# The square roots of the first FFN head's scores move from GpSimd to ScalarE

### Which function is being tuned?

```python
def _route(xf, router_w, correction_bias):          # 64 experts, 8 groups of 8
    scores = jax.nn.sigmoid(xf @ router_w.T)
    sfc = scores + correction_bias[None, :]
    group_scores = top_k(sfc.reshape(T, G, E // G), 2).sum(-1)
    masked = jnp.where(expert_in_best_4_groups, sfc, 0.0)
    _, tidx = jax.lax.top_k(masked, K)               # 8 experts a row
    tw = jnp.take_along_axis(scores, tidx, axis=1)
    tw = tw / (tw.sum(-1, keepdims=True) + 1e-20)
    return (tidx, tw * SCALE)
...
acc + c[:, None] * (jnp.square(relu(xf @ wu)) @ wd)  # for each expert
```

### What was edited?

GpSimd's three refinement steps and VectorE's guess for them go. Once the last exponential of attention is issued, ScalarE waits for the row gains, then takes the square root of the scores and its square. VectorE multiplies the gains, scaled by -0.5, into the mask of chosen experts, and then makes one refinement step: with g = sqrt(score) from ScalarE, the result is (g * g * root - 3) * (-0.5 * gain * mask * g). The shares' transposes and their copy are issued after attention's last products and outputs instead of ahead of them. The rows of the head are normalised on VectorE after step 116 instead of after step 115, and the second half of them is transposed one step later.

```diff
-AMONG_STEPS = HeadPlan(var=115, rows=(116, 116), turn=(117, 117), logits=(118, 118, 118, 118), score=118, route=119,
-                       every=0.3, store=128)
+AMONG_STEPS = HeadPlan(var=115, rows=(117, 117), turn=(117, 118), logits=(118, 118, 118, 118), score=118, route=119,
+                       every=0.3, root=128, store=129)
...
-        pe.wait_ge(self.rc_ready, 1)
+        pe.wait_ge(self.rc_ready, QH if self.spare else 1)
...
-        if self.spare:
-            return
         yield at.root
         a.wait_ge(self.c_ready, 1)
+        if self.spare:
+            nc.scalar.activation(t.guess, score, ACT.Sqrt).then_inc(self.root_ready, 1)
+            a.wait_ge(self.root_ready, 1)
+            nc.scalar.activation(t.fix, t.guess, ACT.Square).then_inc(self.root_ready, 1)
+            return
...
-        yield at.route
-        pool.wait_ge(self.guess_ready, 1)
-        refine_root(nc.gpsimd, Chain(pool, self.root_ready), t.guess, t.root, t.fix)
-
-    def spare_shares(self, v, ch, more):
+
+    def token_gains(self, v, ch):
+
         nc, t = self.m.nc, self.t
-        tt, ts = nc.vector.tensor_tensor, nc.vector.tensor_scalar
         total, gain, fix = t.wsum[:, 0, :], t.wsum[:, 1, :], t.top[:, :, 0]
-        ch.link(ts(total, total, 1.0 / ROUTE_SCALE, None, ALU.mult))
+        ch.link(nc.vector.tensor_scalar(total, total, 1.0 / ROUTE_SCALE, None, ALU.mult))
         ch.link(root_guess(self.m, ch, gain, total))
         refine_root(nc.vector, ch, gain, total, fix)
-        v.wait_ge(self.root_ready, 4 * ROOT_STEPS)
-        ch.link(tt(t.sfc, t.guess, t.struck, ALU.mult))
-        by_quarter = gain.rearrange("p (a k) -> p a k", a=QH).unsqueeze(3).broadcast_to([P, QH, QT, E_ALL])
-        tt(t.rc.rearrange("p k a e -> p a k e"), t.sfc.rearrange("p (a k) e -> p a k e", a=QH), by_quarter,
-           ALU.mult).then_inc(self.rc_ready, 1)
+        ch.link(nc.vector.tensor_scalar(gain, gain, -0.5, None, ALU.mult))
+        nc.vector.tensor_tensor(t.sfc, t.struck, gain.unsqueeze(2).broadcast_to([P, HT, E_ALL]),
+                                ALU.mult).then_inc(self.c_ready, 1)
+
+    def spare_shares(self, v, ch):
+
+        nc, t = self.m.nc, self.t
+        v.wait_ge(self.c_ready, 1)
+        v.wait_ge(self.root_ready, 1)
+        ch.add(nc.vector.tensor_tensor(t.sfc, t.sfc, t.guess, ALU.mult))
+        v.wait_ge(self.root_ready, 2)
+        ch.link(nc.vector.tensor_tensor(t.fix, t.fix, t.root, ALU.mult))
+        for q in range(QH):
+            cols = slice(QT * q, QT * (q + 1))
+            nc.vector.scalar_tensor_tensor(out=t.rc[:, :, q, :], in0=t.fix[:, cols, :], scalar=-3.0, in1=t.sfc[:, cols, :],
+                                           op0=ALU.add, op1=ALU.mult).then_inc(self.rc_ready, 1)
...
             ch.link(ts(t.root, score, 1.0, 1e30, ALU.add, ALU.min))
-            ch.add(nc.vector.reciprocal(score, t.root))
+            ch.link(nc.vector.reciprocal(score, t.root))
             yield more()
-            root_guess(self.m, ch, t.guess, t.root).then_inc(self.guess_ready, 1)
-            yield more()
-            ch.sync()
...
         if self.spare:
-            self.spare_shares(v, ch, more)
+            self.token_gains(v, ch)
+            yield at.root
+            self.spare_shares(v, ch)
             yield at.store
```

More of the change, by code:

```diff
@@ L333, in __init__ @@
         self.route, self.c_ready, self.root_ready = sem("route"), sem("c_ready"), sem("root_ready")
-        self.guess_ready = sem("guess_ready")
         self.rc_ready, self.rcT_done, self.rcT_ready = sem("rc_ready"), sem("rcT_done"), sem("rcT_ready")
```

### Where does the old version spend its time?

One profiled execution on the slowest core, in us unless ns is written; L12 is line 12 of the kernel. 1 busy time (PEld: TensorE's weight loads), 2 busy tenths in 40 slices (PEclk: granted clock), 3 DMA queues, 4 the chain that ended last, 5 costly groups with the idle time before them and its releaser, 6 DMA issues. The chain is left out here.

```text
span 1089.9 us, 21275 instructions
## 1 busy us (share of the span) xinstructions
PE 946.0 (87%) x7613; PEld 555.7 (51%) x7613; DVE 843.6 (77%) x2120; ACT 673.5 (62%) x1038; POOL 518.7 (48%) x554
## 2 busy tenths in 40 slices
PE   3899999999999998959899999664777258999998
PEld 1323333333333332427677888433556247778886
DVE  7789999999899999776985555596776788975553
ACT  5226666666566665636678888585233137788886
POOL 4401201110111010606799999407563037899997
PEclk9869999999999999979999999896899579999999
DMA  4850332142223500015566577000000046776973
GB/s 104 237 161 17 103 78 56 43 128 61 48 79 84 99 3 2 2 53 159 148 186 172 174 193 175 20 1 0 0 0 1 3 111 156 184 186 153 216 194 97
DMA packets 80614, 105.93 MB, mean 97 GB/s; under 512 B 18252, under 2 KB 41602, under 8 KB 80514
## 3 DMA queue, kind: packets, MB, share of 16 engines
q1 hardware_dynamic: 78631, 102.43, 36.5%
q10 hardware_dynamic: 1883, 2.21, 0.7%
HBM read 95.84 MB, written 8.52 MB: 96 GB/s over the span
## 5 line engine op out<-in xcount | busy, mean ns | idle before, releaser
L724 POOL TENSOR_TENSOR f_act_low<-f_act,f_act_high 128x512 fp32r<-128x512 f32 x272 | 353.0, 1314 | 125.1 <-ACT f_act_high L700 117.3
L1633 DVE CUSTOM_DVE_ANT_0 at_rows<-at_rows,at_table_max 128x512 f32<-128x512 f32 x512 | 342.7, 717 | 39.0 <-PE at_rows L1411 29.5
L1580 ACT ACTIVATE at_prob<-at_cols 128x1024 f32<-128x1024 f32 x256 | 248.1, 1021 | 160.4 <-PE at_cols L1452 160.2
L739 DVE SCALAR_TENSOR_TENSOR f_gated<-f_hid,f_cw 128x512 f32<-128x512 f32 x256 | 173.9, 687 | 114.6 <-ACT f_act L705 87.4
L705 ACT ACTIVATE f_act<-f_gated 128x512 f32<-128x512 f32 x272 | 171.6, 631 | 100.6 <-DVE f_gated L739 79.1
L700 ACT CAST f_act_high<-f_act 128x512 fp32r<-128x512 f32 x272 | 164.7, 606 | 0.0
L1464 PE MATMUL at_pv<-at_prob,at_v_stack 128*32 128x512 f32 x1024 | 138.8, 615 | 0.0
L1452 PE MATMUL at_cols<-at_table_cols,flip_sum 64*64 64x512 f16 x2048 | 137.2, 380 | 0.0
L1411 PE MATMUL at_rows<-at_k_stack,at_q_stack 48*64 48x512 bf16 x1024 | 117.8, 404 | 7.0 <-DVE at_maxima L1633 5.9
L671 PE MATMUL f_acc<-f_act_high,wd_high 128*128 128x512 f32 x272 | 108.9, 400 | 9.0 <-POOL f_act_low L724 8.8
L671 PE MATMUL f_acc<-f_act_low,wd_high 128*128 128x512 f32 x272 | 106.3, 391 | 0.0
(11 more groups left out here) (333 smaller groups left out, 1366.3 us busy)
## 6 DMA issues: line engine op xcount, KB each, us to landing
f_cw<-f_c_rows SPq DMA_DIRECT2D x256, 256.0 KB, 4.5
at_table_cols<-bias_rows SPq DMA_DIRECT2D x64, 124.0 KB, 4.4
at_table_max<-bias_rows SPq DMA_DIRECT2D x12, 480.0 KB, 4.8
at_q_stack<-q_parts SPq DMA_DIRECT2D x32, 96.0 KB, 2.4
at_k_stack<-k_parts SPq DMA_DIRECT2D x24, 96.0 KB, 3.5
at_raw_weights<-in_L_ffn_up_w_dram SPq DMA_DIRECT2D x8, 256.0 KB, 4.4
at_raw_weights<-in_L_ffn_down_w_dram SPq DMA_DIRECT2D x8, 256.0 KB, 5.7
at_table_max<-bias_rows ACTq DMA_DIRECT2D x4, 480.0 KB, 6.8
```

What stands on the lines that cost most here:

```text
L724: nc.gpsimd.tensor_tensor(act_l[:, n % PART_SLOTS, :], act[:, n % ACT_SLOTS, :], act_h[:, n % PART_SLOTS, :].bitcast(F32), ALU.subtract).t ...
L739: ins = nc.vector.scalar_tensor_tensor(out=gated[:, n % GATE_SLOTS, :], in0=hid[:, n % HID_SLOTS, :], scalar=0.0, in1=cw[:, k % C_SLOTS, u ...
L1580: act(prob[:, S % 2, 2 * hp:2 * hp + 2, :], s2[:, hp, :, :], ACT.Exp).then_inc(exp_done, 1)
L1633: nc.vector.tensor_tensor_reduce(out=slot, in0=slot, in1=t_max[:, 2 * p.hp + j, c:c + BANK][:, ::-1], scale=1.0, scalar=-3.0e38, op0=ALU.a ...
```

### How fast was the old version?

| | |
|---|---|
| time, median of 3 runs | 1100.75 us (1094.81 to 1101.73) |
| the profiled execution's own time | 1091.64 us |
| its span in the profile | 1089.9 us |
| mean granted clock of TensorE | 0.940 |
| TensorE busy | 946.0 us (87%) |
| VectorE busy | 843.6 us (77%) |
| ScalarE busy | 673.5 us (62%) |
| GpSimd busy | 518.7 us (48%) |

### What was expected?

VectorE's routing chain, slowed by GpSimd, was taken to set attention's end; afterwards ScalarE would: 468.1 to 471.2, then turning 1.2, share operations, output and row sums 2.4, share copy 0.7, ending near 475.4, 5.8 us less. Predicted 1094.5 us, range 1089 to 1100.

### Faster or slower?

Run time went down by 0.63%.

The changed kernel takes 1089.41 us (median, 1085.36 to 1094.62) against 1096.67 us for the kernel before, measured beside it (1093.09 to 1101.94): a ratio of 0.9937, with a 95% interval of 0.9918 to 0.9956, so 0.4 to 0.8% faster.

What follows compares the result with a forecast made beforehand.

Steps and rivals of the forecast that it cites:

- That GpSimd's operations stretch VectorE's from about 5 us to 15: Routing beside attention's tail: without GpSimd's twelve refinement operations, VectorE's stretch from 448 to 463 takes 5 us, not 15.
- the two engines stretch each other: Routing before the first FFN: the GpSimd operation ending at 462.20 and the VectorE work beside it slow one another.
- the sum: Attention's tail: 468.1 plus ScalarE's operations gives 471.2; turning, share operations, outputs, row sums and share copy: end near 475.4.
- That the gains come near 463 us: VectorE's routing: routing and token gains end near 463, ahead of attention's last exponential.
- That the tail hangs on ScalarE, with 3.1 us from the last exponential to the end of the output copy: Attention's tail: from 468.1, table load 1.28, root and square about 0.6 each, output copy 0.6, reaching 471.2 us.
- That the later row normalisation moves the logits by less than half a microsecond: Head's rows before the logits: normalising them later was expected to move the logits by under half a microsecond.
- That attention ends near 475.4, 5.8 us earlier,: Seam between attention and first FFN: attention's end near 475.4 in place of 481.2, some 5.8 us less.
- That the shares still reach memory in time: Share store before the first gated unit: later relative to the stage's end, but still before that unit needs them.
- The slower outcome, with VectorE held back and ScalarE waiting for the gains,: Attention's tail: last output copy held until about 476, late share store delays first gated unit; about 1103 us, chance 0.04.

### Why was the prediction right, and where a step missed?

The main cause: the twelve refinement operations that GpSimd ran beside VectorE's routing are gone, so that the row gains are ready and multiplied into the mask 6.4 us ahead of the last exponential's end (463.0 against 469.4), where before the gains alone came 5.0 us behind it (473.1 against 468.1); and attention's last products no longer queue behind the shares on TensorE. Neither half does it alone in the kernels that were run. From the head's first operation to the FFN's first matmul, the seam in what follows, the whole change gains 4.53 us. The order alone, on the kernel before, gained 1.38 us; the whole change with the shares again ahead of the last products gained 0.68 us; the whole change with GpSimd kept busy on unused data gained 1.43 us. With slow routing the outputs wait for VectorE, and with the old order the products wait for the shares, whose root ScalarE makes only behind the last exponential. With both parts changed, the end hangs on the last exponential and ScalarE's operations behind it.

*That GpSimd's operations stretch VectorE's from about 5 us to 15* was right: from the first pair maximum to the rank sum VectorE took 14.61 us before and 4.61 us after, and 14.62 us again when GpSimd was kept busy. The rows that the forecast compared for this were of different operations, a pair minimum of two inputs beside GpSimd (1.50 us) and a rank sum of one input behind it (0.69 us); the same pair minimum without GpSimd beside it took 0.42 us, which bears the step out. The Trainium skill, SBUF — State Buffer, section Who interferes with whom, says that a VectorE instruction with two inputs in SBUF contends with a GpSimd instruction that reads SBUF. The trace agrees for VectorE's side: the pair maximum and minimum, of two inputs, took 0.42 us each alone and 1.15 and 1.50 us beside GpSimd. The prediction also said that the two engines stretch each other. GpSimd's half of that hardly shows: a product of 128 x 512 took 1.27 us at 440.2 us with VectorE idle, and the nine products beside VectorE's routing took 1.04 to 1.42 us, 1.26 on average. It changed nothing in the sum.

*That the gains come near 463 us* was right: 462.99.

*That the tail hangs on ScalarE, with 3.1 us from the last exponential to the end of the output copy* was right in its terms: table load 1.28, root and square 0.63 each, output copy 0.57, 3.08 us in all. The Trainium skill, ScalarE: Activation LUTs, section What ACT_TABLE_LOAD costs, gives about 1.28 us for the load and about 1.38 us more for a drain with every switch. The trace agrees on the load alone: it started 0.02 us behind the last exponential and the root 0.02 us behind the load, so no drain shows here.

*That the later row normalisation moves the logits by less than half a microsecond* was the step that failed, in size and in what it looked at. Counted from the head's first operation, ScalarE took up the logits 0.8 us earlier (15.9 against 16.7 us), but the last exponential ended 1.6 us later, in all three traces in which the rows are normalised and transposed late against all three in which they are early. With the rows early again and all else as changed, the FFN's first matmul came 0.73 us sooner still. The price was in TensorE's granted clock, 0.57 instead of 1.00 over the 8 us around the logits, and the sum had no term for it.

*That attention ends near 475.4, 5.8 us earlier,* came out at 476.06, 5.15 us earlier as the two traces stand and 4.8 us counted from the head's first operation. Its terms add up to 475.5, not 475.4, and two misses partly cancel in it: the last exponential ended 1.6 us later, while the turn, the last share operations, the row sums and the share copy behind the output copy took 3.57 us in place of 4.3, as VectorE's share operations ran ahead of the turn and beside it.

*That the shares still reach memory in time* was right: the first gated unit stood at 486.7 with VectorE busy right up to it. In the kernel before with the order alone changed it waited 0.33 us for the loads, so there was little room left there.

*The slower outcome, with VectorE held back and ScalarE waiting for the gains,* was tried by keeping GpSimd busy. ScalarE waited 2.29 us, yet the FFN began 1.43 us earlier than before, not later, about as much as the new order alone gains (1.38 us).

The measured 0.63% (0.44 to 0.82%) is about 6.9 us, 4.8 to 9.0. The seam explains 4.5. By the end of the FFN the gain in the two traces was 3.5 us (265.59 against 269.06 us from the head's first operation to the state-space stage's first VectorE operation), and the stages behind it differ by more than that between executions. Where the rest of the median lies, or whether it is noise, stays open. So it is luck, in part, that the measured gain lies so near the 5.8 us of the sum: the seam gave less, and the rest came from no step of it. The time of 1089.41 us lies 0.4 us inside the low end of the range, as the three runs of before that the forecast started from had a median of 1100.75 us, and the 17 runs of it beside the changed kernel 1096.67.

### What carries over to other kernels?

Work on GpSimd that seems free because GpSimd is idle can be paid by VectorE: compare the same VectorE operation beside it and without it in a timeline before you price it. When a side chain is woven into a stage's tail, look at both ends of it, how fast the chain is and what stands behind it in each engine's order; here either repair alone was worth a third or less of what both were worth at the FFN's first matmul. And place a piece that splits TensorE's work with an eye on the granted clock, not only on what it delivers sooner.

### What was not expected of the hardware?

Moving a piece of TensorE's work later and splitting it brought the logits forward and still made the exponentials later, through the clock. Here are windows of the changed kernel, in which the rows are normalised and the second half of them transposed a step later than before, and then of the same kernel with both put back a step earlier. They lie over the same two stretches, about 5.7 to 13.2 us and 13.2 to 21.2 us behind the head's first operation. The columns are the stretch and its length, busy us and instructions of TensorE, its weight loads, VectorE, ScalarE and GpSimd, the granted clock, the DMA share and GB/s.

```profile
431.00:438.50 7.50, 4.66 (x50) 1.78 (x42) 4.88 (x16) 2.97 (x4) 3.33 (x7) 1.00 0.00 0
438.50:446.50 8.00, 8.00 (x57) 3.74 (x61) 3.67 (x3) 2.65 (x3) 1.27 (x2) 0.57 0.01 4
```

```profile
430.60:438.10 7.50, 5.41 (x46) 2.33 (x50) 5.45 (x17) 1.66 (x3) 1.85 (x6) 0.77 0.00 1
438.10:446.10 8.00, 7.68 (x86) 3.61 (x90) 3.73 (x4) 4.85 (x7) 2.69 (x3) 1.00 0.01 4
```

With the rows late, TensorE was at 2.4 GHz through the first stretch, 4.66 of 7.5 us busy with gaps, and then mostly at 1.2 GHz (0.57) through the second, where it had work all the time: eight products took 1.93 us there instead of 1.07. With the rows early it was the other way round, 0.77 in the first stretch and 1.00 in the second, where the logits and the next step's scores are due. The other four traces of this study fall into the same two groups: 1.00 and then 0.57 in the two with the rows late, 0.77 and then 1.00 in the two with the rows early.

With the rows late the logits' matmuls started 1.5 us sooner behind the head's first operation (13.2 against 14.7 us). From there to the start of the second exponentials behind them, the same work of TensorE took 8.6 us instead of 5.5 (438.47 to 447.09 us against 439.58 to 445.12). So the lower clock cost 3.1 us there, twice what the earlier start had won. It came in both orders; it cost more where it met work that the exponentials waited for. Why it came when it did was not tried.

The table load did not wait with the instruction it serves. In the changed kernel with GpSimd kept busy on unused data it ran at 467.10, right behind the last exponential, while the square root for which it was loaded waited for the row gains until 470.67; so its 1.28 us were hidden there.
